# Query projection and its square sums moved into the end of the preceding group, key norm moved forward

**Profile.** One profiled execution on the slowest core, in us unless ns is written; L12 is line 12 of the kernel. 1 busy time (PEld: TensorE's weight loads), 2 busy tenths in 40 slices (PEclk: granted clock), 3 DMA queues, 4 the chain that ended last, 5 costly groups with the idle time before them and its releaser, 6 DMA issues.

```text
span 624.7 us, 10153 instructions
## 1 busy us (share of the span) xinstructions
PE 553.7 (89%) x3688; PEld 459.2 (74%) x3688; DVE 391.9 (63%) x767; ACT 215.7 (35%) x376; POOL 319.1 (51%) x249
## 2 busy tenths in 40 slices
PE   3766679699898979799999989799999989999995
PEld 3666568587686858687887868687887868888884
DVE  5858656789978683868937383658737563333332
ACT  2442313246444343344332322334422223222221
POOL 4614100356976655435835344345835456666663
PEclk9969898799999899999999899899999999999999
DMA  7279502957777757959856568469746669889860
GB/s 250 64 289 284 182 1 57 252 148 217 265 237 246 265 173 226 277 160 265 240 176 208 157 189 212 145 201 253 244 148 201 201 196 272 256 246 287 262 204 34
DMA packets 84401, 127.91 MB, mean 205 GB/s; under 512 B 7424, under 2 KB 42368, under 8 KB 84352
## 3 DMA queue, kind: packets, MB, share of 16 engines
q1 hardware_dynamic: 81760, 124.13, 65.6%
q10 hardware_dynamic: 2592, 3.15, 1.5%
HBM read 103.91 MB, written 23.33 MB: 204 GB/s over the span
## 4 chain that ended last, share of the span: by engine, by line
PE 68%; DVE 24%; issue 4%; ACT 1%; DMA 1%; POOL 0%; DVEq 0%; POOLq 0%; SPq 0%; ACTq 0%
PE FF L1011 18%; PE FF L1013 17%; PE FF L1012 17%; PE AT L1011 2%; PE AT L1013 2%; PE AT L1012 2%; PE AT L1051 2%; PE AT L1125 2%; PE AT L1103 2%; DVE prob L751 2%; DVE nw L619 1%; PE AT L1138 1%; DVE nw L620 1%; DVE prob L774 1%; PE AT L1088 1%
## 5 line engine op out<-in xcount | busy, mean ns | idle before, releaser
L362 POOL TENSOR_TENSOR h_lo<-hid,h_hi 128x512 fp32r<-128x512 f32 x96 | 124.7, 1299 | 151.9 <-ACT h_hi L520 151.8
L358 POOL TENSOR_TENSOR hid<-t_gate,hid 128x512 f32<-128x512 f32 x96 | 126.3, 1315 | 92.5 <-DVE hid L885 92.5
L1011 PE MATMUL FF<-x_hi,up_w 128*128 128x512 f32 x384 | 157.4, 410 | 11.9 <-DVE t_gate L872 7.5
L872 DVE SCALAR_TENSOR_TENSOR t_gate<-t_gate,FF 128x512 f32<-128x512 f32 x96 | 65.6, 684 | 140.2 <-ACT t_gate L511 139.9
L1012 PE MATMUL FF<-x_lo,up_w 128*128 128x512 f32 x384 | 152.3, 397 | 0.0
L1013 PE MATMUL FF<-x_hi,up_w 128*128 128x512 f32 x384 | 152.3, 396 | 0.0
L511 ACT ACTIVATE t_gate<-FF 128x512 f32<-128x512 f32 x96 | 57.4, 598 | 233.8 <-PE FF L1013 233.0
L1011 PEld LDWEIGHTS FF<-x_hi,up_w 128*128 128x128 f32 x384 | 73.7, 192 | 32.0 <-issue 9.7
L1013 PEld LDWEIGHTS FF<-x_hi,up_w 128*128 128x128 f32 x384 | 73.6, 192 | 16.2
L1012 PEld LDWEIGHTS FF<-x_lo,up_w 128*128 128x128 f32 x384 | 73.7, 192 | 13.3
L885 DVE TENSOR_TENSOR hid<-FF,cb 128x512 f32<-128x512 f32 x96 | 66.2, 689 | 26.1 <-PE FF L1013 16.2
(11 more groups left out here) (132 smaller groups left out, 767.4 us busy)
## 6 DMA issues: line engine op xcount, KB each, us to landing
up_w<-w_dram SPq DMA_DIRECT2D x79, 512.0 KB, 4.9
dn_w<-w_dram SPq DMA_DIRECT2D x79, 256.0 KB, 4.8
cb<-c_dram SPq DMA_DIRECT2D x64, 192.0 KB, 3.9
wr<-w_ffn SPq DMA_DIRECT2D x24, 384.0 KB, 4.9
w_dram<-up_w SPq DMA_DIRECT2D x17, 512.0 KB, 4.0
cb<-c_dram SPq DMA_DIRECT2D x64, 128.0 KB
w_dram<-ws SPq DMA_DIRECT2D x7, 768.0 KB, 5.5
w_dram<-dn_w SPq DMA_DIRECT2D x17, 256.0 KB, 4.0
```

The lines of the kernel that those rows point to most:

```text
L358: G.tensor_tensor(hid[i % 2][:], t_gate[i % 2][:], hid[i % 2][:], ALU.mult).then_inc(sem["h"], 1)
L362: G.tensor_tensor(h_lo[i % 3][:], hid[i % 2][:], h_hi[i % 3][:].bitcast(F32), ALU.subtract)\
L872: V.scalar_tensor_tensor(t_gate[i % 2][:], t_gate[i % 2][:], 1.0, G_BANK, ALU.add, ALU.mult)\
L1011: T.matmul(dst, left[0], right[0], start=first, stop=False)
```

**Timings so far.**

| what | value |
|---|---|
| time, median of 3 | 626.66 us |
| profiled execution, time | 627.76 us |
| profiled execution, span | 624.7 us |
| granted TensorE clock, mean | 0.968 |
| TensorE busy | 553.7 us (89%) |
| VectorE busy | 391.9 us (63%) |
| ScalarE busy | 215.7 us (35%) |
| GpSimd busy | 319.1 us (51%) |
| share of the chain that ended last | TensorE 68%, VectorE 24%, issue 4% |

**Task.**

```
x = x + xattn(layernorm(x), ctx)
    q = ln_heads(x @ Wq + bq)                    # 16 heads of 16, each normed by itself
    k = ln_heads(ctx @ Wk + bk); v = ctx @ Wv + bv   # main rows 0..47, and rows 48..63 with weights of their own
    out = (softmax(q k^T * 0.25) v, main + dca) @ Wo + bo
x = x + ffn(layernorm(x))
    probs = softmax(x @ gate^T); the best 8 of 32 experts, those under 0.05 dropped, weights normed to 1
    out = sum over experts of c_e * ((silu(x @ Wg_e^T) * (x @ Wu_e^T)) @ Wd_e^T)
```

**Change tried.** The query projection of group g (three splits and the bias, for two halves), its squares on ScalarE and its sums on VectorE stood in slots 0 to 3 of group g - 1's loop. They now stand in slots 61 to 66 of the loop before that, and, for group 1, at the end of the part ahead of the loop. The low half of x, which the projection reads, moves from slots 65 and 66 to 58 and 60. The key projection, key squares and key sums move one to two slots forward, and so do the root (`head_seed`, `head_scale`) and the head norms. The key and query transposes keep their slots; the transposes and the copy of the combined shares go one slot back.

```diff
 ScalarE, ahead of the loop:
             copy_combined(0)
+            query_squares(1, 0)
+            query_squares(1, 1)
             steps = {
-                1: [(query_squares, 0)], 2: [(query_squares, 1)], 3: [(key_squares, 0)], 4: [(key_squares, 1)],
+                1: [(key_squares, 0)], 2: [(key_squares, 1)],
...
-                66: [(copy_combined,)]}
-            ahead = {57: [(x_high, 0)], 58: [(x_high, 1)]}
+                67: [(copy_combined,)]}
+            ahead = {57: [(x_high, 0)], 58: [(x_high, 1)], 62: [(query_squares, 0)], 64: [(query_squares, 1)]}
 VectorE:
             x_low(1, 1)
+            query_sums(1, 0)
+            query_sums(1, 1)
             steps = {
-                2: [(query_sums, 0)], 3: [(query_sums, 1), (key_sums, 0)], 4: [(key_sums, 1)], 5: [(head_seed,)],
-                6: [(head_scale,)], 7: [(key_norm, 0)], 8: [(key_norm, 1)], 9: [(query_norm, 0), (query_norm, 1)],
+                1: [(key_sums, 0)], 2: [(key_sums, 1)], 3: [(head_seed,)], 4: [(head_scale,)], 5: [(key_norm, 0)],
+                6: [(key_norm, 1)], 7: [(query_norm, 0)], 8: [(query_norm, 1)],
...
-                     65: [(x_low, 0)], 66: [(x_low, 1)]}
+                     58: [(x_low, 0)], 60: [(x_low, 1)], 64: [(query_sums, 0)], 66: [(query_sums, 1)]}
 TensorE:
             combined_transposes(0)
+            project_q(1, 0)
+            project_q(1, 1)
             steps = {
-                0: [(project_q, 0)], 1: [(project_q, 1)], 2: [(project_k, 0)], 3: [(project_k, 1)], 8: [(k_transposes,)],
+                0: [(project_k, 0)], 1: [(project_k, 1)], 8: [(k_transposes,)],
...
-                52: [(x2_transposes, 1)], 55: [(logits,)], 65: [(combined_transposes,)]}
-            ahead = {56: [(x_transposes, 0)], 57: [(x_transposes, 1)]}
+                52: [(x2_transposes, 1)], 55: [(logits,)], 66: [(combined_transposes,)]}
+            ahead = {56: [(x_transposes, 0)], 57: [(x_transposes, 1)], 61: [(project_q, 0)], 63: [(project_q, 1)]}
```

**Effect.** Change in run time: -2.7%.

The kernel after takes 610.02 us (median of 4 runs, 609.41 to 610.73) beside 627.12 us before (median of 4): ratio 0.9728, 95% interval 0.9704 to 0.9751, so 17.1 us less. The forecast was 614 us, 608.5 to 620.5.

What follows compares the result with a forecast made beforehand. TensorE was taken to set the main loop's pace. Up to 11.3 + 4.5 = 16 us could be won; with new up-product and query waits against it and a shorter combined-shares wait, about 12.5 us, giving 614 us, range 608.5 to 620.5.

Steps and rivals of the forecast that it cites:

- key wait: At group starts in the loop, TensorE's key transposes wait for normed keys; 11.3 us in all should nearly vanish.
- The first reason: At the boundary, two projections, squares and sums leave the way, so the last key sum is ready some 4 us earlier.
- The up product: At slot 7 it may wait for VectorE, which does the root's rest ahead of it; estimated cost 1 us a group.
- The wait for the combined shares: TensorE's wait, 4.3 us in four, should shrink by 1 or 2 us with more TensorE work ahead of it.
- their low half: Behind the router, the queries may wait for the low half of x; estimated cost 0.5 us a group.
- The clock: After each key wait in the loop, slower matmuls cost about 1.5 us more; 4.5 us in all could be won.
- the sum: Over the whole kernel, gains less new waits were put at about 12.5 us saved.

**Why the prediction was right, and where its steps were off.**

The time lay inside the forecast range, near its lower end: 610.0 us against 614 us, 608.5 to 620.5, and 17.1 us saved where about 12.5 had been added up. The main cause is that TensorE no longer waits at the starts of groups 1 to 3 for the normed keys: 18.5 us of key wait became 7.2 us, all of it ahead of the loop. With only the key steps moved forward and the queries left at the boundary, that wait went in the same way, and the kernel took 620.1 us, 6.8 us less. The query projection, moved to where TensorE waited for VectorE's router, cut the waits there from 6.7 to 3.6 us. And the granted clock falls at two places of the loop instead of five. In all that is 11.4 us less idle and 5.2 us less busy time for the same 3688 matmuls.

- The key wait was to vanish nearly, 11.3 us: right to the tenth. Nothing is left of it in the loop.
- It was to vanish because two projections leave the boundary, so that the last key sum is ready some 4 us earlier, and because root and norm run two slots ahead. The first reason was wrong. With only the queries moved, and the key steps left in their slots, the key transposes waited 18.4 us as ever, because the matmuls ahead of them had shrunk as much; the kernel took 622.1 us. With only the key steps, root and norm moved two slots forward and the queries left at the boundary, the wait in the loop was zero, at 620.1 us. What counts is how many slots lie between the root and the transposes that wait for it. The root was not held by the sums alone, as the prediction had it: before, at the second boundary, the last sum ended at 254.89 us and the root's seed started at 256.84 us, since VectorE's list had a copy in between that waits for TensorE. Against the start of slot 6 on TensorE (256.03 us before, 250.85 us after), the last sum came 2.2 us earlier and the root 4.1 us.
- The up product was to wait 1 us a group instead: right for the second and third boundary (1.04 and 1.01 us). At the first that was too little: 2.63 us for a gate that stood behind the root's seed, and 0.74 us more, so that this boundary gained 1.6 us and not 4 (from the first transpose of the combined shares, at 100.40 and 99.46 us, to the second score product, at 143.40 and 140.90 us).
- The wait for the combined shares was to shrink by 1 or 2 us, and the queries were to wait 0.5 us a group for their low half: both too dark. The first shrank by 3.5 us, though part of it now stands at the gate, so that the router stretches as a whole gained 3.1 us; and there was no wait for the low half. The query projection lands just where TensorE used to wait for VectorE's router. With the whole change but the projection behind the router, the kernel took 619.6 us, 9.5 us more than with it ahead.
- The clock was to give 1.5 us back at each of the three boundaries: the total was near (4.5 forecast, 5.2 measured), the place was not, and that the total fits is luck. The first boundary still loses its clock (0.66 in its window). The second and third keep it, as they do in every kernel measured without the key wait. The third saving comes from a stretch that was no boundary, near 350 us, which had 0.83 before and has 1.00 now. And the clock is not a price of each wait by itself: with only the key waits gone it fell at two other places instead, near 235 and 485 us, and the busy time stayed at 489.0 us against 488.9 us; only with the whole change did it drop, to 483.7 us, counted from the loop's preparation on.

This joint part was not in the sum. The halves by themselves give 4.8 and 6.8 us, the whole 17.1 us. Of the 6.8 us that the traces show for the whole beyond its halves (15.65 less 2.73 and 6.11), 4.7 us is busy time. Its size is uncertain: the kernel with only the queries moved spread over 6 us (618.94 to 624.91), and its trace is of the slowest run.

The sum had two more terms at nothing. A wait of 1.65 us for the up weights' transfer at the first boundary went. About 0.9 us of the difference between the two profiles comes from group 0's part ahead of the loop, which the change leaves as it was. Against these the new waits for gate and up step at the three boundaries came to 5.4 us, where 3 us had been allowed. So the nearness of the time rests in part on errors that cancelled.

What in a stretch decides whether the clock falls stays open: before, one pair of waits of 0.68 and 0.50 us recurred alike ahead of the second and third router stretch, and only the second lost its clock behind it; the kernel after has the same pair in both and lost it in neither. Its four runs agree (mean granted clock 0.976 or 0.977 in each, at most 0.973 in any run of the other kernels), but whether the change itself keeps the clock up near 350 us, or only the place to which it shifts the waits in time, no run here tells.

The Trainium skill, in TensorE: Matmul & The Clock Gate, section "What's actually happening", says that the array's clock has two rates, and that the lower one is the default which activity releases. The trace agrees as far as it goes: the same matmul shape follows its predecessor after 0.43 us behind a long wait and 0.23 us otherwise, the two levels of 1.2 and 2.4 GHz.

**What to carry to other kernels.**

When one engine waits in order for another's chain, count the slots between the chain's start and the instruction that waits, and look at what stands ahead of the chain's start in its own engine's list; work taken out from ahead of both shortens the cover together with the chain and leaves the wait. Put such work where the waiting engine idles for something else, here the router. And judge waits together: here, with one kind of wait taken away, the clock fell at other places instead, and two changes worth 4.8 and 6.8 us by themselves were worth 17.1 us together.

**What the runs showed of the hardware.**

A step of the root on VectorE that takes 0.29 us in most places took 1.24 us at 109.25 us in the kernel after, while a subtraction of GpSimd ran from 108.96 to 110.34 us; before, one took 1.26 us at 396.41 us. This lengthened the very chain that TensorE waits for. The Trainium skill, in SBUF — State Buffer, section "SBUF: two separate sides", says that a VectorE instruction with two inputs in SBUF and a GpSimd instruction that reads SBUF shut each other out for the whole of the instruction. The row agrees: the step ended at 110.49 us, right behind the subtraction.

The kernels differ in how far their runs spread. With the projection behind the router the runs spread over 6.6 us (615.12 to 621.75), and the two shorter ones had the higher mean granted clock (0.973 against 0.967 and 0.964). The kernel after, with no fall behind the second boundary in its trace, spread over 1.3 us. Falls alone do not make the spread: with only the key steps moved forward the trace has as many, and the runs spread over 1.6 us.
